# Summing the high and low halves of gathered rows in the same 256 PSUM columns, with three matmuls a chunk

## The chip, the cores and the metric

The kernel runs on one core of one Trainium2 chip. The metric is the device time of one execution in microseconds (us), from three runs of the program before the change: a median of 3571.38 us, between 3570.61 and 3578.31. The profile is of one execution of its own. Its engines are called PE (TensorE matmul), PEld (TensorE weight load), DVE (VectorE), ACT (ScalarE), POOL (GpSimd) and SP (SyncE).

## The reference

One graph layer, then one mixture-of-experts layer, over 12500 nodes of 256 features. The graph has 212500 weighted edges, which come sorted by their target node; a name such as `src` says here which node a row is added to.

```python
h = layernorm(x) @ W
x = x + segment_sum(h[edge_col] * edge_val[:, None], edge_row, 12500) + bias
xn = layernorm(x) * gamma + beta
w = softmax(top2(xn @ Wr + br))          # 2 of 8 experts
x = x + sum over the 2 of  w_e * (gelu(xn @ W1[e] + b1[e]) @ W2[e] + b2[e])
```

## The kernel before

**Stages.** Up to about 780 us of the span the kernel sorts the edges into a list in DRAM and writes h to a table in DRAM. Each row of that table has 512 fp16 values: the high half of h (256 values) and then the low half (what rounding the high half to fp16 lost). From about 780 to 3110 us comes the tile stage, with which the change deals: 98 tiles of 128 nodes. The blocks of the routed experts follow, to 3574 us.

**Units, passes and chunks.** The edge list is cut into units. A unit has 8 chunks of 128 edges. POOL gathers the table rows of a unit with 8 indirect DMAs (line 828) into one of 4 places of `stage`. 232 units are gathered. A tile needs the units from `lo_i[t]` to `end_i[t]`; a unit on the border of two tiles is used by both, so there are 326 passes of a unit through PE, three or four a tile. For each pass DVE builds `target` (lines 1441 to 1454): for each chunk a matrix of 128 edges by 128 nodes with the edge weights, once as a high and once as a low fp16 half.

**PE's loop.** `chunks(b)` adds a tile up in the PSUM bank `psA`. A matmul with the bias starts the group (L1907). A hardware loop (`pe.Fori`, L1910) goes over the tile's passes, with bounds that are loaded from a table and with addresses that depend on the loop's register, so that an instruction for registers stands ahead of each matmul. For each chunk L1916 multiplies high weights with both halves of the rows (512 columns), and L1918 low weights with the high half (256 columns, the same ones as the first 256 of L1916). A tiny matmul (L1921) ends the group and signals `s_agg`.

**DVE's part of a tile.** `step(t)` first builds the targets of the next tile (`ahead`), then runs `epilogue(t)`: it waits for `s_agg`, adds `x` and `psA[:, 0:256]` (L1509), adds `psA[:, 256:512]` (L1511), and normalises the sum into `zb` (L1477 to L1497). PE transposes `zb` (L1936) for the router and the experts.

**What else PE does in a tile.** In the order of its queue after `chunks(t)`: a first layer of a dense expert (`hidden`, L1971), half of a second layer (`expert`, L1988), the transposes of `zb` (L1936), the other half of the second layer, and the router's logits (L1941, L1943). Nothing of this is reordered: each engine runs its list as written.

**Rings.** A place of `stage` is free for unit u when PE is through with unit u - 4 (`s_summed`, which SP turns into `s_room`); `target` has 8 places. `s_add` are semaphores of the last stage, where POOL adds expert rows to the output.

Of the kernel before, what the change touches and what calls it, by code (L numbers as in the profile page):

```python
# [5 lines left out]
def gnn_moe_layer_kernel(  # L6
# [47 lines left out]
    ALU = mybir.AluOpType  # L54
    ACT = mybir.ActivationFunctionType
    ds = bass.ds
    AX = mybir.AxisListType

    P = 128
    N, D = x.shape  # L60
    E = src.shape[0]
    NE, _, HID = W1.shape
    KD = D // P
    KH = HID // P
    NT = -(-N // P)
# [49 lines left out]
    RY = 8  # L115
# [7 lines left out]
    NBL = until[-1]  # L123
# [14 lines left out]
    with ctx:  # L138
        ctx.enter_context(nc.allow_non_contiguous_dma(reason="small constants, one element per row"))

        def sb(name, shape, dt):
            return ctx.enter_context(nc.sbuf_tensor(name, shape, dt))

        def sem(name):
            return ctx.enter_context(nc.semaphore(name))
# [16 lines left out]
        bias_hl = sb("bias_hl", [1, 2 * D], fp16)  # L162
# [3 lines left out]
        one_h = sb("one_h", [1, P], fp16)  # L166
# [14 lines left out]
        xt = [sb(f"xt{i}", [P, D], fp32) for i in range(2)]  # L181
        zb = [sb(f"zb{i}", [P, D], fp32) for i in range(2)]
# [90 lines left out]
        stage = node(fp16, RU * UNIT)  # L273
        target = node(fp16, TR * TGT)
# [20 lines left out]
        yo = blk(fp32, RY, 2, D)  # L295
# [111 lines left out]
        psA, psH, psY, psT, psM = bank[0], bank[2:6], [bank[1], bank[6]], bank[7][:, 0:2 * P], bank[7][:, 2 * P:4 * P]  # L407
# [49 lines left out]
        s_eqq = sem("s_eqq")  # L457
        s_pattern = sem("s_pattern")
        s_rh = sem("s_rh")
        s_spairs = sem("s_spairs")  # L460
        s_digits = sem("s_digits")
        s_digit = sem("s_digit")
        s_made = sem("s_made")
# [20 lines left out]
        s_gat = [sem(f"s_gat{k}") for k in range(RU)]  # L484
        s_gath = sem("s_gath")
        s_rel = sem("s_rel")
        s_pairs = sem("s_pairs")
        s_eq = sem("s_eq")
        s_tgt = sem("s_tgt")
        s_summed = sem("s_summed")  # L490
# [2 lines left out]
        s_x1 = sem("s_x1")  # L493
        s_z = sem("s_z")
        s_own3 = sem("s_own3")
# [39 lines left out]
        s_mlast = sem("s_mlast")  # L535
        s_own = sem("s_own")
        s_wsel = sem("s_wsel")
        s_add = [sem(f"s_add{i}") for i in range(RY)]
        s_zin = [sem(f"s_zin{i}") for i in range(RZ)]
        s_turn = sem("s_turn")  # L540
        s_zT = sem("s_zT")
# [8 lines left out]
        def reached(eng, s, value, gate=True):  # L550

            if isinstance(value, int):
                if value > 0:
                    eng.wait_ge(s, value)
                return
            eng.wait_ge(s, value)
            if gate:
                eng.sem_inc(s_gate, 1)

        NSMALL = 3 * KD + NHC + SB + 2  # L560
        OWN = 11
        OWN3 = OWN + 1
        OFFSET = float(POS // 2 + POS * (POS // 2))

# [29 lines left out]
        def ring_count(j, ring):  # L595
            return j // ring + 1
# [154 lines left out]
        def _(pool):  # L751
# [95 lines left out]
                        in_=zt[:, j % 4, :], in_offset=None).then_inc(s_put[j % 4], 16)  # L847

            def added(n):
                pool.wait_ge(s_add[n % RY], 32 * ring_count(n, RY))  # L850

            def add(n):
                if n == 0:
                    pool.wait_ge(s_ost, 32)
                    for p in range(2):
                        pool.wait_ge(s_xst[p], 16 * len([t for t in routed if t % 2 == p]))
                    pool.wait_ge(s_rows, 2 * NPART)
                if n >= 2:
                    added(n - 2)
                if 1 <= n <= RY or n in until:  # L860
                    added(n - 1)
                elif n > RY:
                    other = pool.value_load(start_i[0:1, n:n + 1], min_val=0, max_val=32)  # L863
                    reached(pool, s_add[(n - 1) % RY], other + 32 * (ring_count(n - 1, RY) - 1))
                pool.wait_ge(s_yo, 2 * (n + 1))
                for a in range(2):
                    pool.indirect_dma_start(  # L867
                        out=out, out_offset=bass.IndirectOffsetOnAxis(ap=ids[:, n % RY, a:a + 1], axis=0),
                        in_=yo[:, n % RY, a, :], in_offset=None, compute_op=ALU.add).then_inc(s_add[n % RY], 16)

            placed = 0
            for n in range(NBL):
# [1 line left out]
                    put(j)  # L874
                placed = puts_before_add(n)
                add(n)
            for k in range(RY):
                pool.wait_ge(s_add[k], 32 * len(range(k, NBL, RY)))

        @block.scalar
# [240 lines left out]
        def _(dve):  # L1122
# [284 lines left out]
            def records(B):  # L1407
                dve.wait_ge(s_spread, BATCH * (B + 1))
                if B >= 4:
# [15 lines left out]
                    dest[:, :, :, 2].unsqueeze(3).to_broadcast([P, BATCH, RQ, RUN]), ALU.add).then_inc(s_posted, 1)  # L1425

            nc.vector.tensor_scalar(ps_pairs, pair_no[:, 0:Q, :].rearrange("p q e -> p (q e)").bitcast(u32), 0, None,
                                    ALU.bitwise_or).then_inc(s_spairs, 1)
            dve.wait_ge(s_spairs, 1)
            for g in range(NGRP):  # L1430
                build(g)
                if g % BATCH == 1 and g > BATCH:
# [66 lines left out]
            def epilogue(t):  # L1499
                dense = t in set_of  # L1500
                c, q = set_of.get(t, (0, 0))
                rows = acc[:, c % 2, q, :] if dense else accr[:, t % 2, :]
                dve.wait_ge(s_agg, t + 1)
                dve.wait_ge(s_xl[t % 2], 16 * (t // 2 + 1))
                if dense and c >= 2:
                    dve.wait_ge(s_ost, 16 * c)
                if not dense:
                    reached(dve, s_xst[t % 2], 16 * len([r for r in routed if r < t and r % 2 == t % 2]))
                nc.vector.tensor_tensor(rows, xt[t % 2][:, :], psA[:, 0:D], ALU.add).then_inc(s_own3, 1)  # L1509
                dve.wait_ge(s_own3, OWN3 * t + 1)  # L1510
                nc.vector.tensor_tensor(rows, rows, psA[:, D:2 * D], ALU.add).then_inc(s_x1, 1)  # L1511
                dve.wait_ge(s_x1, t + 1)
                reached(dve, s_tr, t - 1)
                reached(dve, s_zst[t % 2], 16 * len([r for r in routed if r < t and r % 2 == t % 2]))
                normalise(zb[t % 2][:, :], rows, s_own3, OWN3 * t + 1, twice=True).then_inc(s_z, 1)

            def x_low(t):
                c, q = set_of[t]
# [158 lines left out]
            def step(t):  # L1677
# [7 lines left out]
                if t < NT:  # L1685
                    epilogue(t)
# [32 lines left out]
            for k in range(2):  # L1719
# [4 lines left out]
            nc.vector.memset(xTl[:, 0, :, :].rearrange("p k n -> p (k n)"), 0.0).then_inc(s_clear, 1)  # L1724
            nc.vector.tensor_scalar(ps_pair.bitcast(u32), pair_no[:, :, :].rearrange("p s e -> p (s e)").bitcast(u32), 0,
                                    None, ALU.bitwise_or).then_inc(s_pairs, 1)
            dve.wait_ge(s_pairs, 1)
            ahead(0)
            for t in range(NEX + LAG + 1):
                step(t)  # L1730
# [14 lines left out]
            def block_owners(n):  # L1745
                z = zin[:, n % RZ, :, :]
                dve.wait_ge(s_zin[n % RZ], 16 * ring_count(n, RZ))
                if n >= RY:
                    dve.wait_ge(s_add[n % RY], 32 * (n // RY))
                nc.vector.tensor_copy(ids[:, n % RY, :], z[:, :, D].bitcast(i32))  # L1750
                for k in range(2):
                    ins = nc.vector.scalar_tensor_tensor(mine_w[:, k, :], z[:, :, D + 1 + k], block_e[:, n:n + 1],
                                                         z[:, :, D + 3 + k], ALU.is_equal, ALU.mult)
                ins.then_inc(s_own, 1)
                dve.wait_ge(s_own, n + 1)
                nc.vector.tensor_tensor(wsel[:, n % 4, :], mine_w[:, 0, :], mine_w[:, 1, :], ALU.add).then_inc(s_wsel, 1)
# [23 lines left out]
        def _(pe):  # L1780
# [22 lines left out]
            for b in range(NT):  # L1803
# [5 lines left out]
                if b in step1:  # L1809
# [4 lines left out]
                             stop=True).then_inc(s_firsts, 1)  # L1814

            for i in range(NT // 2):
                pe.wait_ge(s_mask2, 2 * i + 1)
                for k in range(NBK):
# [5 lines left out]
                    for e in range(2):  # L1824
                        nc.tensor.matmul(ps_pos[k][:, 0:BC], before_h[:, :], mask2[:, i % 2, e, cols], start=(e == 0),
                                         stop=False)
                    nc.tensor.matmul(ps_pos[k][:, 0:BC], weigh[0:NT, i:i + 1].to_broadcast([NT, P]), carry[0:NT, cols],
                                     start=False, stop=True).then_inc(s_place, 1)
                if i == 3:
                    pe.wait_ge(s_sums, 1)  # L1830
                    nc.tensor.matmul(ps_tab2[0:B1, 0:1], before_f[0:B1, 0:B1], runs_in[0:B1, NGRP - 1:NGRP], start=True,
                                     stop=True)
                    nc.tensor.matmul(ps_tab2[:, 4:4 + B1], base_b[0:B1, :], before_f[0:B1, 0:B1], start=True,
                                     stop=True).then_inc(s_bases, 1)
                if i == 6:
                    pe.wait_ge(s_moves, 1)
                    nc.tensor.matmul(ps_tab[0:B1, NGRP:2 * NGRP], step_f[0:B1, 0:B1], move[0:B1, :], start=True,
                                     stop=True)
                    nc.tensor.matmul(ps_tab2[:, P:P + NU], ones_h[0:NT, :], over[0:NT, :], start=True,
                                     stop=True).then_inc(s_fins, 1)  # L1840
# [63 lines left out]

            def chunks(b):
                reached(pe, s_x1, b, gate=False)
                nc.tensor.matmul(psA[:, :], one_h[:, :], bias_hl[:, :], start=True, stop=False)  # L1907
                first = pe.value_load(lo_i[0:1, ds(b, 1)], min_val=0, max_val=NU)
                end = pe.value_load(end_i[0:1, ds(b, 1)], min_val=1, max_val=NU + 1)
                with pe.Fori(first, end) as u:  # L1910
                    i = u + b
                    reached(pe, s_gath, u + 1, gate=False)
                    reached(pe, s_tgt, i + 1, gate=False)
                    for c in range(RUN):
                        at, rows = (i % TR) * TGT + (c // 2) * (2 * P) + c % 2, (u % RU) * UNIT + c * (2 * D)
                        nc.tensor.matmul(psA[:, :], target[:, ds(at, P, 2)], stage[:, ds(rows, 2 * D)], start=False,  # L1916
                                         stop=False)
                        last = nc.tensor.matmul(psA[:, 0:D], target[:, ds(at + TGT // 2, P, 2)],  # L1918
                                                stage[:, ds(rows, D)], start=False, stop=False)
                    last.then_inc(s_summed, 1)  # L1920
                nc.tensor.matmul(psA[:, 0:1], zero_h[:, 0:P], zero_h[:, 0:1], start=False,  # L1921
                                 stop=True).then_inc(s_agg, 1)
# [91 lines left out]
            for t in range(NEX + LAG + 1):  # L2014
                i = t - LAG
# [61 lines left out]
                                                stop=(m == KH - 1 and r == 2))  # L2077
                last.then_inc(s_by, 1)

            pe.wait_ge(s_own3, OWN3 * (NT - 1) + 2)  # L2080
            pe.wait_ge(s_rows, 2 * NPART)
            turn(0)
            past = None
# [41 lines left out]
```

## Time and profile before

| what | value |
|---|---|
| time, median of 3 runs | 3571.38 us (3570.61 to 3578.31) |
| the profiled execution | 3576.09 us, of which the span is 3574.3 us |
| PE busy, whole span | 3064.1 us (86%), 20407 matmuls |
| DVE busy | 2422.0 us (68%) |
| POOL busy | 2438.4 us (68%) |
| ACT busy | 1304.1 us (36%) |
| mean granted clock of TensorE | 0.947 of full speed |

How to read it: the busy shares are averages over three stages with different limits. Matmuls are pipelined and their ends are modelled, so that a matmul that is shown as 379 ns long can be followed by the next one 216 ns later; the distance between starts is what counts. POOL's busy time leaves out what lies between two of its DMA instructions.

### The profile page before, as it was taken

What the parts mean: (1) busy time and instruction counts of PE and PEld (TensorE: products, weight loads), DVE (VectorE), ACT (ScalarE), POOL (GpSimd) and SP (SyncE); (2) the same over time, 40 slices, a digit from 0 to 9 for tenths busy, and PEclk for the clock granted to TensorE, in tenths of its full rate; (3) what the DMA queues carried; (4) which work ended last, traced back from release to release, by engine and by line L of the source; (5) the groups of instructions that cost most, each with busy time, mean ns of one, the idle gap of its engine ahead of it and who ended that gap; (6) DMA issues with size and microseconds to landing.
All of it is one profiled execution on the core that took longest, in us unless ns stands there. A gap on an engine that the chain in (4) does not pass through costs nothing. (4 is left out here: it accounts for less than half of the span.)

```text
span 3574.3 us, 76156 instructions
## 1 busy us (share of the span) xinstructions
PE 3064.1 (86%) x20407; PEld 2007.5 (56%) x20407; DVE 2422.0 (68%) x6625; ACT 1304.1 (36%) x2778; POOL 2438.4 (68%) x2468
## 2 busy tenths in 40 slices
PE   6679788816799899999999999999999999999896
PEld 3445455503455555555555555555555555578785
DVE  9599665615666777776777776777767776656563
ACT  1363698800122232322223222323222323256563
POOL 1151277777777777777777777777777777767755
PEclk9899899957899999999999999999999999999998
DMA  4342111113444434343434444444444443666554
GB/s 147 110 136 73 33 34 34 26 41 112 124 116 121 121 108 129 111 127 110 125 115 126 116 122 117 123 118 123 117 121 121 117 122 112 122 180 150 122 93 68
DMA packets 274188, 388.22 MB, mean 109 GB/s; under 512 B 93605, under 2 KB 208874, under 8 KB 273898
## 3 DMA queue, kind: packets, MB, share of 16 engines
q0 software_dynamic: 118496, 275.02, 29.4%
q1 hardware_dynamic: 107640, 68.83, 7.0%
q10 hardware_dynamic: 47764, 40.76, 3.7%
q8 instruction: 152, 2.49, 0.3%
q14 instruction: 136, 1.11, 0.1%
HBM read 318.01 MB, written 66.40 MB: 108 GB/s over the span
## 5 line engine op out<-in xcount | busy, mean ns | idle before, releaser
L828 POOL DMA_INDIRECT area<-h_table,listed x1856 | 1777.8, 958 | 584.3 <-issue 552.9
L1916 PE MATMUL twin<-area 128*128 x2608 | 905.6, 393 | 107.7 <-POOLq L827 58.0
L1918 PE MATMUL twin<-area 128*128 x2608 | 729.6, 280 | 0.0
L1916 PEld LDWEIGHTS twin<-area 128*128 x2608 | 260.6, 100 | 461.8 <-issue 240.5
L1454 DVE TENSOR_TENSOR area<-area,twin 128x1024 f16 x652 | 419.1, 684 | 106.0 <-DVE area L1446 90.1
L1019 ACT ACTIVATE area<-bank,b_t 128x512 f32<-128x512 f32 x256 | 175.9, 687 | 789.7 <-PE bank L1971 476.3
L1971 PE MATMUL bank<-area,w1h 128*128 128x512 f16 x1024 | 305.2, 380 | 0.0
L796 POOL DMA_INDIRECT edge_list<-area,didx x256 | 247.0, 965 | 76.3 <-issue 76.3
L1918 PEld LDWEIGHTS twin<-area 128*128 x2608 | 260.6, 100 | 54.2 <-issue 0.6
L1988 PE MATMUL bank<-w2h,area 128*128 128x256 f16 x1536 | 287.1, 285 | 0.0
L1441 DVE TENSOR_SCALAR twin<-listed x326 | 53.6, 164 | 319.1 <-issue 244.7
L1988 PE MATMUL twin<-w2h,area 128*128 128x256 f16 x1536 | 267.2, 273 | 0.0
L781 POOL TENSOR_TENSOR area<-area 128x256 f16<-128x256 f32 x98 | 71.4, 734 | 284.0 <-ACT area L908 283.6
L1561 DVE TENSOR_TENSOR area<-area 128x512 f16<-128x512 f32 x384 | 244.8, 690 | 22.5 <-ACT area L1021 22.3
L867 POOL DMA_INDIRECT out_dram<-area,ids x114 | 190.7, 1673 | 101.4 <-DMA out_dram<-area,ids 46.1
L1019 ACT ACTIVATE area<-twin,b_t 128x512 f32<-128x512 f32 x128 | 88.0, 687 | 447.2 <-PE twin L1971 256.1
L1004 ACT ACTIVATE xT<-bank,bet,gam 128x128 f32<-128x128 f32 x196 | 78.9, 453 | 426.7 <-PE bank L1936 426.7
L963 ACT ACTIVATE area<-twin 128x512 f16<-128x512 f32 (+1 forms) x448 | 229.5, 567 | 11.8 <-PE twin L1856 11.6
L1446 DVE TENSOR_TENSOR area<-twin,rel 128x1024 f16<-128x1024 f16 x326 | 225.5, 692 | 11.7 <-DVE rel L1443 0.5
L1988 PE MATMUL bank<-w2l,area 128*128 128x256 f16 x768 | 218.8, 285 | 0.0
L1988 PE MATMUL twin<-w2l,area 128*128 128x256 f16 x768 | 209.4, 273 | 0.0
L1856 PE MATMUL twin<-area 128*128 128x512 f16 (+1 forms) x448 | 165.3, 380 | 49.4 <-ACT area L955 35.9
(351 smaller groups left out, 6175.4 us busy)
## 6 DMA issues: line engine op xcount, KB each, us to landing
area<-h_table,listed POOLq DMA_INDIRECT x1856
area<-in_x_dram SPq DMA_DIRECT2D x194, 128.0 KB, 2.1
area<-zs SPq DMA_DIRECT2D x57, 264.0 KB, 3.4
h_table<-area SPq DMA_DIRECT2D x97, 128.0 KB, 1.7
xt<-in_x_dram ACTq DMA_DIRECT2D x97, 128.0 KB
area<-in_L_ffn_W_dram ACTq DMA_DIRECT2D x16, 512.0 KB, 3.8
area<-z_rows SPq DMA_DIRECT2D x50, 132.0 KB, 2.4
out_dram<-area ACTq DMA_DIRECT2D x50, 128.0 KB
```

The source lines that it names most:

```text
L796: pool.indirect_dma_start(out=list_v, out_offset=bass.IndirectOffsetOnAxis(ap=didx[B % 4][:, j, r:r + 1], axis=0), in_=record[:, B % 4, j, ...
L828: pool.indirect_dma_start(out=stage[:, (k % RU) * UNIT + 2 * D * c:(k % RU) * UNIT + 2 * D * (c + 1)], out_offset=None, in_=h_table[:, :], ...
L867: pool.indirect_dma_start(out=out, out_offset=bass.IndirectOffsetOnAxis(ap=ids[:, n % RY, a:a + 1], axis=0), in_=yo[:, n % RY, a, :], in_o ...
L963: nc.scalar.activation(ohs[:, g % 2, PER * j:PER * j + w, :].rearrange("p c s -> p (c s)"), slot(n)[:, 0:w * P], ACT.Exp, scale=SHARP).the ...
L1019: nc.scalar.activation(h32[:, m, :], psD[(i * KH + m) % 3][:, :], ACT.Gelu, scale=1.0 / WSCALE, bias=b1_t[:, e * KH + m:e * KH + m + 1])
L1446: nc.vector.tensor_tensor(equal[:, :, :, :], pair_of.unsqueeze(1).to_broadcast([P, RUN // 2, P, 2]), rel[:, :].rearrange("p (j e) -> p j e ...
L1454: made = nc.vector.tensor_tensor(target[:, ds((i % TR) * TGT + part * (TGT // 2), TGT // 2)].rearrange("p (j s e) -> p j s e", j=RUN // 2, ...
L1561: nc.vector.tensor_tensor(hl[:, i % 2, m, :], h32[:, m, :], hh[:, i % 2, m, :], ALU.subtract).then_inc(s_hl, 1)
L1916: nc.tensor.matmul(psA[:, :], target[:, ds(at, P, 2)], stage[:, ds(rows, 2 * D)], start=False, stop=False)
L1918: last = nc.tensor.matmul(psA[:, 0:D], target[:, ds(at + TGT // 2, P, 2)], stage[:, ds(rows, D)], start=False, stop=False)
L1971: last = nc.tensor.matmul(psD[n_bank % 3][:, :], a, r, start=(k == 0 and n == 0), stop=(k == KD - 1 and n == 2))
L1988: last = nc.tensor.matmul(half_bank(q), a, r[:, e, m, :], start=(m == 0 and n == 0), stop=(m == KH - 1 and n == 2))
```

## The change

PE's sum of high-half rows and its sum of low-half rows go into the same 256 columns. The 512-column matmul of a chunk becomes two of 256 columns, both with the same high weights: one with the high half of the rows and one with the low half. The bias matmul of a tile is split likewise. DVE then has one addition a tile instead of two. Beside that, `s_spairs` is folded into `s_pairs`, and the eight semaphores `s_add` become two.

```diff
-        s_spairs = sem("s_spairs")
+        s_pairs = sem("s_pairs")
...
-        s_add = [sem(f"s_add{i}") for i in range(RY)]
+        s_add = [sem(f"s_add{i}") for i in range(2)]
...
-        OWN3 = OWN + 1
+        OWN3 = OWN
...
             def added(n):
-                pool.wait_ge(s_add[n % RY], 32 * ring_count(n, RY))
+                pool.wait_ge(s_add[n % 2], 32 * ring_count(n, 2))
...
-                    reached(pool, s_add[(n - 1) % RY], other + 32 * (ring_count(n - 1, RY) - 1))
+                    reached(pool, s_add[(n - 1) % 2], other + 32 * (ring_count(n - 1, 2) - 1))
...
-                nc.vector.tensor_tensor(rows, xt[t % 2][:, :], psA[:, 0:D], ALU.add).then_inc(s_own3, 1)
-                dve.wait_ge(s_own3, OWN3 * t + 1)
-                nc.vector.tensor_tensor(rows, rows, psA[:, D:2 * D], ALU.add).then_inc(s_x1, 1)
+                nc.vector.tensor_tensor(rows, xt[t % 2][:, :], psA[:, 0:D], ALU.add).then_inc(s_x1, 1)
...
                 if n >= RY:
-                    dve.wait_ge(s_add[n % RY], 32 * (n // RY))
+                    dve.wait_ge(s_add[n % 2], 32 * ring_count(n - RY, 2))
...
-                nc.tensor.matmul(psA[:, :], one_h[:, :], bias_hl[:, :], start=True, stop=False)
+                for k in range(2):
+                    nc.tensor.matmul(psA[:, 0:D], one_h[:, :], bias_hl[:, k * D:(k + 1) * D], start=(k == 0), stop=False)
...
-                        nc.tensor.matmul(psA[:, :], target[:, ds(at, P, 2)], stage[:, ds(rows, 2 * D)], start=False,
-                                         stop=False)
+                        for k in range(2):
+                            nc.tensor.matmul(psA[:, 0:D], target[:, ds(at, P, 2)], stage[:, ds(rows + k * D, D)],
+                                             start=False, stop=False)
                         last = nc.tensor.matmul(psA[:, 0:D], target[:, ds(at + TGT // 2, P, 2)],
                                                 stage[:, ds(rows, D)], start=False, stop=False)
```

PE's list at the start of a tile's loop, before: the bias matmul, and the first two chunks. `twin` is the name that holds `psA`, `area` holds `target` and `stage`, and `ISA` is an instruction for registers (FUSED_REGOPS in the profile).

```order
L1907 MATMUL twin<-bias_hl,one_h 128x512
L1910 UNCONDITIONAL_BRANCH
L1910 ISA
L1916 ISA x2
L1916 MATMUL twin<-area 128x512
L1918 ISA
L1918 MATMUL twin<-area 128x256
L1916 ISA
```

The same place after the change. The line numbers of the new file are lower by one or two.

```order
L1905 MATMUL twin<-bias_hl,one_h 128x256 x2
L1908 UNCONDITIONAL_BRANCH
L1908 ISA
L1915 ISA x2
L1915 MATMUL twin<-area 128x256
L1915 ISA
L1915 MATMUL twin<-area 128x256
L1917 ISA
L1917 MATMUL twin<-area 128x256
L1915 ISA
```

A chunk had two matmuls and two instructions for registers; it has three of each. The loop has 24 matmuls a pass, where it had 16.

DVE's list at a tile's epilogue, before, from the end of the target loop on:

```order
L1466 COMPARE_AND_BRANCH
L1509 TENSOR_TENSOR area<-xt,twin 128x256
L1511 TENSOR_TENSOR area<-area,twin 128x256
L1477 BN_STATS stats<-area 128x6
L1479 BN_AGGR mv<-stats 128x2
```

And after the change:

```order
L1465 COMPARE_AND_BRANCH
L1508 TENSOR_TENSOR area<-xt,twin 128x256
L1476 BN_STATS stats<-area 128x6
L1478 BN_AGGR mv<-stats 128x2
L1481 TENSOR_SCALAR ve<-mv 128x1
```

One addition is gone, with the wait between the two; what follows keeps its order.

## Rows read from the trace of the kernel before

**Rows 1.** The page: busy time, and the span in 40 slices

```profile
PE 3064.1 (86%) x20407; PEld 2007.5 (56%) x20407; DVE 2422.0 (68%) x6625; ACT 1304.1 (36%) x2778; POOL 2438.4 (68%) x2468
PE   6679788816799899999999999999999999999896
PEclk9899899957899999999999999999999999999998
```

**Rows 2.** Line 828, POOL's gathers: durations, and what its idle time waited for

```profile
L828 POOL DMA_INDIRECT area<-h_table,listed x1856: 940/946/1494, 776.7 to 3132.9; - x186
  issue: 552.9, 1814
  SPq L685: 17.1, 17
  DMA area<-h_table,listed: 11.2, 15
```

**Rows 3.** Waits of PE, 780 to 3110 us: total us, times, longest

```profile
PE bank L1936 <- DVE zb L1497: 113.3, 42, 9.9
PE twin L1916 <- POOLq L827: 58.0, 21, 10.5
```

**Rows 4.** Waits of PE, 1000 to 3100 us

```profile
PE bank L1936 <- DVE zb L1497: 79.4, 35, 6.2
PE twin L1916 <- POOLq L827: 29.0, 16, 3.7
PE twin L1916 <- DVE area L1454: 3.8, 2, 3.3
```

**Rows 5.** Line 1916 alone, by stretch: its matmuls, weight loads, PE clock

```profile
1000.00:1500.00 500.00, 189.46 (x560) 55.12 (x560) 0.98 0.42 118
1500.00:2000.00 500.00, 188.59 (x560) 54.99 (x560) 0.98 0.42 120
2000.00:2500.00 500.00, 190.55 (x560) 55.23 (x560) 0.99 0.42 120
2500.00:3100.00 600.00, 228.82 (x679) 66.70 (x680) 0.98 0.42 120
```

**Rows 6.** Timeline of PEld in two passes of one tile, and its end

```profile
2036.72 0.10 PEld L1916 LDWEIGHTS twin<-area 128*128 x1 [0.49 <-issue]
...
2039.78 0.10 PEld L1916 LDWEIGHTS twin<-area 128*128 x1 [0.66 <-issue]
2039.90 0.10 PEld L1918 LDWEIGHTS twin<-area 128*128 x1
2040.06 0.10 PEld L1916 LDWEIGHTS twin<-area 128*128 x1
2040.21 0.10 PEld L1918 LDWEIGHTS twin<-area 128*128 x1
2040.37 0.10 PEld L1916 LDWEIGHTS twin<-area 128*128 x1
...
2042.48 0.09 PEld L1921 LDWEIGHTS twin<-zero_h 1*128 1x128 f16 x1 [0.32 <-issue]
```

**Rows 7.** Timeline of PE, late in the pass before that

```profile
2038.69 0.38 PE L1916 MATMUL twin<-area 128*128 x1
2038.91 0.27 PE L1918 MATMUL twin<-area 128*128 x1
2039.02 0.38 PE L1916 MATMUL twin<-area 128*128 x1
```

**Rows 8.** Register instructions of lines 1916 and 1918: ns min/median/max

```profile
L1916 PEldq FUSED_REGOPS  x2934: 46/74/179, 788.3 to 3105.8; - x196
L1918 PEldq FUSED_REGOPS  x2608: 46/51/51, 788.7 to 3105.9; - x187
```

**Rows 9.** Line 1511, the DVE addition that goes

```profile
L1511 DVE TENSOR_TENSOR area<-area,twin x98: 420/421/423, 804.5 to 3107.5; 128x256 f32<-128x256 f32 x98
```

**Rows 10.** Timeline of PE at half clock: two chunks

```profile
2019.46 0.63 PE L1916 MATMUL twin<-area 128*128 x1
2019.89 0.42 PE L1918 MATMUL twin<-area 128*128 x1
2020.10 0.63 PE L1916 MATMUL twin<-area 128*128 x1
```

More of the change, by code:

```diff
@@ L486, in gnn_moe_layer_kernel @@
         s_rel = sem("s_rel")
-        s_pairs = sem("s_pairs")
         s_eq = sem("s_eq")
@@ L868, in add @@
                         out=out, out_offset=bass.IndirectOffsetOnAxis(ap=ids[:, n % RY, a:a + 1], axis=0),
-                        in_=yo[:, n % RY, a, :], in_offset=None, compute_op=ALU.add).then_inc(s_add[n % RY], 16)
+                        in_=yo[:, n % RY, a, :], in_offset=None, compute_op=ALU.add).then_inc(s_add[n % 2], 16)
             placed = 0
@@ L876, in _ @@
                 add(n)
-            for k in range(RY):
-                pool.wait_ge(s_add[k], 32 * len(range(k, NBL, RY)))
+            for k in range(2):
+                pool.wait_ge(s_add[k], 32 * len(range(k, NBL, 2)))
         @block.scalar
@@ L1427, in _ @@
             nc.vector.tensor_scalar(ps_pairs, pair_no[:, 0:Q, :].rearrange("p q e -> p (q e)").bitcast(u32), 0, None,
-                                    ALU.bitwise_or).then_inc(s_spairs, 1)
-            dve.wait_ge(s_spairs, 1)
+                                    ALU.bitwise_or).then_inc(s_pairs, 1)
+            dve.wait_ge(s_pairs, 1)
             for g in range(NGRP):
@@ L1514, in epilogue @@
                 reached(dve, s_zst[t % 2], 16 * len([r for r in routed if r < t and r % 2 == t % 2]))
-                normalise(zb[t % 2][:, :], rows, s_own3, OWN3 * t + 1, twice=True).then_inc(s_z, 1)
+                normalise(zb[t % 2][:, :], rows, s_own3, OWN3 * t, twice=True).then_inc(s_z, 1)
             def x_low(t):
@@ L1726, in _ @@
                                     None, ALU.bitwise_or).then_inc(s_pairs, 1)
-            dve.wait_ge(s_pairs, 1)
+            dve.wait_ge(s_pairs, 2)
             ahead(0)
@@ L1915, in chunks @@
                         at, rows = (i % TR) * TGT + (c // 2) * (2 * P) + c % 2, (u % RU) * UNIT + c * (2 * D)
-                        nc.tensor.matmul(psA[:, :], target[:, ds(at, P, 2)], stage[:, ds(rows, 2 * D)], start=False,
-                                         stop=False)
+                        for k in range(2):
+                            nc.tensor.matmul(psA[:, 0:D], target[:, ds(at, P, 2)], stage[:, ds(rows + k * D, D)],
+                                             start=False, stop=False)
                         last = nc.tensor.matmul(psA[:, 0:D], target[:, ds(at + TGT // 2, P, 2)],
@@ L2078, in second_layer @@
                 last.then_inc(s_by, 1)
-            pe.wait_ge(s_own3, OWN3 * (NT - 1) + 2)
+            pe.wait_ge(s_own3, OWN3 * (NT - 1) + 1)
             pe.wait_ge(s_rows, 2 * NPART)
```

## The prediction

> **What bounds the kernel now.** I first read the page's busy row and its slices [rows 1]: PE is at 86%, and its digit is 9 in nearly every slice of the tile stage. That looks like a kernel bound by PE, but matmul spans overlap, so I went to the engine with the steadiest rhythm. POOL's gathers [rows 2] take 946 ns each and run from 776.7 to 3132.9 us: 2356 us for 1856 of them, 1.27 us apart. Of their idle time 553 us is "issue", 0.3 us ahead of each; only some 31 us is waiting for anything else. So POOL never stops: the tile stage now runs at the pace of the gathers. That is 232 units x 10.15 us, or 23.8 us for each of 98 tiles.
>
> Then I asked how far PE is behind that pace. Its waits for others in the stage are 113 us for `zb` and 58 us for gathered rows [rows 3]; from 1000 us on they are 79.4, 29.0 and 3.8 us, 112 us in all [rows 4]. Over the same 2100 us the granted clock is 0.98 to 0.99 [rows 5]. The two levels are 1.2 and 2.4 GHz, so a mean of 0.982 loses 1.8% of 2100 us, 37 us, to stretches at 1.2 GHz. PE's slack from 1000 us on is thus about 112 + 37 = 149 us, 7% of the stretch. PE is nearly a second bound, and how the change alters PE's own time decides.
>
> **What sets the time of a pass on PE.** By the array a chunk takes 0.325 us: the L1916 starts are 0.33 us apart, 0.22 us for 512 columns and 0.11 us for 256 [rows 7]. Eight chunks are 2.60 us. The last pass of a tile is alike: its end is signalled at 2042.48, 2.70 us after its first load, with an issue gap ahead [rows 6].
>
> **The change, part by part.**
> - *Matmuls.* A chunk still streams 768 columns: 0.22 + 0.11 us becomes 3 x 0.11 us [rows 7], nothing on the array. The third weight load, 0.10 us long [rows 6], fits beside a 0.11 us matmul. Cost by the array: 0.
> - *Issue.* A chunk has three groups of register instruction, load and matmul. No row shows the added one. Its nearest rows are L1918's (only one of the two addresses changes, as in the new group): 0.13 us. The bound from above is L1916's 0.15 us; from below, if the array hid all of it that it could, a pass would take the 2.60 us of the array plus its 0.80 us border, 3.40 us, or 0.34 us more. I take 0.129 us: 0.28 + 0.13 = 0.41 us a chunk, against 0.33 us for the array. Issue is now the bound inside the pass too, so nothing is caught up: 8 x 0.41 + 0.80 = 4.09 us a pass, 1.03 us more.
> - *The sum on PE.* From 1000 us on L1916 ran 2359 times [rows 5], 295 passes: 295 x 1.03 = 304 us. The split bias matmul is 98 static instructions, below 10 us in all, hidden while PE's first register loads run; 0.
> - *DVE.* One addition of 0.42 us [rows 9] and its semaphore wait go: 98 x 0.45 = 44 us. It lies between `s_agg` and `zb`, so it can only help where PE waits for `zb`, in 42 of 98 tiles [rows 3].
> - *What the added time first eats.* PE waits for `zb` because DVE, which builds the next tile's targets first, reaches the epilogue late. DVE's work starts at the same point (the logits of the tile before) as PE's chunks, so 3.1 us more of chunks (three passes) and 0.45 us less on DVE shorten each of these waits by 3.5 us. They are 2.3 us on average and at most 6.2 us [rows 4]: I leave 20 of the 79 us. POOL now has spare time, so the waits for rows shrink too, but tiles come in threes and fours of passes and the ring has four places: I leave 10 of the 33 us. The stretches at 1.2 GHz follow PE's idle stretches; with these gone, I give the 37 us back whole.
> - *Sum.* From 1000 us on: 304 - 112 - 37 + 20 + 10 = 185 us. Before 1000 us, 31 passes add 32 us against the 63 us of waits there (113.3 - 79.4 + 58.0 - 29.0, [rows 3, 4]); of these I let 5 us through. In the last stage PE and POOL have the same work. POOL's last gathers now end closer to PE's last chunk, since it waits for room by then: -5 us. By the passes alone that is 185. But the 295 passes include those that follow a wait or a stretch at 1.2 GHz, where issue had run ahead and part of the 1.03 us is hidden: at 1.2 GHz a chunk is 0.64 us on the array [rows 10], and the added group costs nothing. A mean clock of 0.982 means 3.6% of the time at 1.2 GHz; with the passes that follow such a stretch I take 5% of the 304 us: -15 us. So +170 us on the profiled 3576.1 us is 3746 us; the median of the runs is 4.7 us below the profiled one, which gives **3741 us**, 4.8% slower.
> - *Semaphores.* POOL's add n waits for adds n - 1 or n - 2 as before, only counted on two semaphores; the merge of `s_pairs` is one wait at the start. 0.
>
> The page "TensorE: Matmul & The Clock Gate" of the Trainium skill ("Back-to-back issue gap") puts the distance of isolated warm matmuls at N/2.4 + 2.5 ns, 109 ns for 256 columns and 216 ns for 512. The trace agrees where the array is the limit. By that rule a chunk would go from 325 to 327 ns, and the change would cost PE under 1 us a tile; that is the first rival below.
>
> **The rivals.**
> 1. *No change.* Issue of the added group hides behind the array, or is much cheaper than L1918's: PE then adds no more than the bound from below, 0.34 us a pass, 100 us in 295 passes, inside the 149 us of slack; POOL keeps the pace and the saved 44 us of DVE are worth nothing, since DVE isn't the bound. 3571 us. For it: identical columns. Against it: the 3.06 us a pass [rows 6], which the array doesn't explain. Chance 0.06.
> 2. *Faster.* DVE's 0.45 us a tile pulls `zb` forward and the whole loop with it. The place is the `zb` wait, the price at most 44 us, but POOL has only 31 us of waits to give back [rows 2]: 3540 us at best. It decides only if a pass gets longer by less than 0.3 us. Chance 0.04.
> 3. *Issue-bound, as computed.* 3741 us. Chance 0.80.
> 4. *Issue-bound and worse coupled.* PE has no slack left then and POOL some 5% (170 of 3130 us), and they are linked by four places; if each tile of four passes waits about 2 us for rows, one third of 98 tiles add some 65 us: 3806 us. Chance 0.06.
> 5. *Clock.* In a pass the array now streams 2.6 of 4.09 us. If that thins its work enough that the clock falls to 1.2 GHz during chunks, a pass takes 8 x 0.64 + 0.80 = 5.9 us [rows 10], so the 295 passes add another 1.8 us each, some 530 us. If it does so a fifth of the time: +105 us, 3845 us. Slices of the sorting stage show digits of 7 and 8 with a clock of 9 [rows 1], and there PE's matmuls are short too. Chance 0.04.
>
> **How the numbers follow.** The likeliest case is the third. Its own range comes from the issue group: at 0.15 us a pass gains 1.2 us, +50 us in all; if a quarter of the added issue is hidden, -75 us. I widen the upper end a little for the fourth case: 3670 to 3805 us. Faster or slower by over 0.2% (7 us) is about what a measurement of this kernel can tell from no change: slower 0.90 (cases 3 to 5), the same 0.06, faster 0.04.
>
> **What would show it.** In the changed kernel L1915 and L1917 have 7824 matmuls, and their weight loads come 0.13, 0.13 and 0.15 us apart throughout a pass, not only at its start; passes that follow each other are 4.1 us apart. PE's wait for `zb` falls below 30 us; POOL's gathers show waits for SP's `s_room` of over 100 us in all, and end about 170 us later, near 3300 us. The clock of the stage is 0.99 or more. If the loads are 0.11 us apart, the issue term is wrong; if passes take 4.1 us and the stage still ends near 3133 us, the slack was larger than I read it.

## The result, and the profile after

The changed kernel takes 3712.45 us (median of 4 runs, 3706.03 to 3717.68) against 3574.77 us for the kernel before in the same comparison. The ratio is 1.0385, with a 95% interval of 1.0363 to 1.0407: 3.9% slower, 138 us. The forecast was 3741 us, with a range of 3670 to 3805 us. The profiled execution took 3706.03 us, its span 3704.3 us, 130 us more than before.

The page of the changed kernel, its busy row and two of its slice rows, as in [rows 1]:

```profile
PE 3226.7 (87%) x23113; PEld 2242.4 (61%) x23113; DVE 2391.5 (65%) x6527; ACT 1303.6 (35%) x2778; POOL 2446.9 (66%) x2468
PE   6679788636999999999999999999999999999896
PEclk8899899857999999999999999999999999999998
```

PE has 2706 matmuls more (2608 in the chunks, 98 for the bias), and DVE's share fell, but that says nothing yet: PE's digits were 9 before too. The stage shows where the time is. The addition that stays in the epilogue, L1508, in the changed kernel (durations in ns, then the first and the last start):

```profile
L1508 DVE TENSOR_TENSOR area<-xt,twin x98: 407/413/422, 800.8 to 3245.6; 128x256 f32<-128x256 f32 x98
```

From the first tile's epilogue to the last are 2444.8 us, where the addition that went had 804.5 to 3107.5, 2303.0 us [rows 9]: 142 us more. Ahead of the first one the kernel gained 4 us (half a us of it only because the addition that stays is the earlier of the two), and behind the last one it gained 8 us (span less 3245.6, against span less 3107.5), since POOL's last gathers end nearer to PE's last chunk. The sum is the 130 us.

The gathers, and the waits of PE from 1000 to 3100 us, in the changed kernel, as in [rows 2] and [rows 4]:

```profile
L827 POOL DMA_INDIRECT area<-h_table,listed x1856: 940/946/1479, 773.5 to 3261.1; - x186
  issue: 554.6, 1785
  SPq L684: 149.6, 63
  DMA area<-h_table,listed: 5.2, 7
```

```profile
PE twin L1915 <- issue: 101.4, 159, 1.0
PE twin L1915 <- DVE area L1453: 17.2, 27, 0.7
PE twin L1915 <- POOLq L826: 5.4, 8, 0.9
PE bank L1935 <- DVE zb L1496: 2.5, 3, 0.8
```

The roles have changed. A gather takes what it took (946 ns), but POOL now waits 150 us for SP, that is, for room in `stage`, where it waited 17 us. PE's waits for other engines have shrunk from 112 us to 25 us, and less than that is real: the 35 waits put down to DVE's targets and POOL's rows are 0.65 us long on average (17.2 + 5.4 us), as long as the 159 of "issue" (0.64 us). They are the same idle time between two passes, into which another engine's signal happened to fall. What is left is 2.5 us for `zb`; beyond that PE waits for its own instruction stream. Two passes of one tile on PEld show that; the "issue" at 1458.34 is a pass's border, and L1920 ends the tile:

```profile
1458.34 0.23 PEld L1915 LDWEIGHTS twin<-area 128*128 x2 [0.80 <-issue]
1458.60 0.10 PEld L1917 LDWEIGHTS twin<-area 128*128 x1
...
1462.43 0.23 PEld L1915 LDWEIGHTS twin<-area 128*128 x2 [0.80 <-issue]
...
1464.12 0.22 PEld L1915 LDWEIGHTS twin<-area 128*128 x2
1464.37 0.10 PEld L1917 LDWEIGHTS twin<-area 128*128 x1
1464.52 0.22 PEld L1915 LDWEIGHTS twin<-area 128*128 x2
1464.77 0.10 PEld L1917 LDWEIGHTS twin<-area 128*128 x1
...
1465.86 0.09 PEld L1920 LDWEIGHTS twin<-zero_h 1*128 1x128 f16 x1
```

In the middle of a pass a chunk takes 0.40 us (1464.12 to 1464.52), where 768 columns are 0.33 us of array. Passes that follow each other are 4.09 us apart (1458.34 to 1462.43), where they were 3.06 us apart [rows 6]. The last pass of the tile takes 3.43 us to the signal (1462.43 to 1465.86), where it took 2.70 us [rows 6]. This tile is no exception: from 1000 to 3100 us the median of the following passes, by the starts of their first weight loads, is 3.05 us before and 4.09 us after, and that of the last passes 2.71 and 3.43 us. And the clock of the stage, by the rows of L1917 in four stretches (busy time of PE and of PEld with their counts, granted clock, DMA share, GB/s):

```profile
1000.00:1500.00 500.00, 150.67 (x536) 51.81 (x536) 1.00 0.39 113
1500.00:2000.00 500.00, 146.60 (x522) 50.44 (x522) 1.00 0.39 112
2000.00:2500.00 500.00, 146.41 (x522) 50.32 (x521) 1.00 0.38 111
2500.00:3100.00 600.00, 179.32 (x638) 61.58 (x638) 1.00 0.39 113
```

The counts add up to 2218, 277 passes in 2100 us, where the kernel before did 295 [rows 5]: 7.57 us a pass against 7.12. The clock stands at 2.4 GHz all the time, although the array streams for less of a pass than before.

### The profile page after: what moved, and what is told of

It is laid out like the page before. It is cut to its first block and busy times, and to the rows that moved or that the text cites. A ratio compares the mean times of both kernels' runs of the same rounds, so it can differ in the third digit from the quotient of the medians.

```text
span 3704.3 us, 84075 instructions
## 1 busy us (share of the span) xinstructions
PE 3226.7 (87%) x23113; PEld 2242.4 (61%) x23113; DVE 2391.5 (65%) x6527; ACT 1303.6 (35%) x2778; POOL 2446.9 (66%) x2468
## 5 line engine op out<-in xcount | busy, mean ns | idle before, releaser
L1915 PE MATMUL twin<-area 128*128 x5216 | 1073.5, 285 | 161.3 <-issue 111.6
L1915 PEld LDWEIGHTS twin<-area 128*128 x5216 | 506.0, 98 | 452.7 <-issue 227.9
L1917 PE MATMUL twin<-area 128*128 x2608 | 743.2, 285 | 0.1
L1917 PEld LDWEIGHTS twin<-area 128*128 x2608 | 256.0, 98 | 84.6 <-issue 1.8
L1987 PE MATMUL bank<-w2h,area 128*128 128x256 f16 x1536 | 267.2, 273 | 0.0
L1987 PE MATMUL bank<-w2l,area 128*128 128x256 f16 x768 | 209.3, 273 | 0.0
```

The lines of the kernel that those rows point to most:

```text
L1915: nc.tensor.matmul(psA[:, 0:D], target[:, ds(at, P, 2)], stage[:, ds(rows + k * D, D)], start=False, stop=False)
L1987: last = nc.tensor.matmul(half_bank(q), a, r[:, e, m, :], start=(m == 0 and n == 0), stop=(m == KH - 1 and n == 2))
```

## Experiments

All ratios are to the kernel before, measured beside each experiment on the same chip, with a 95% interval. Differences in us between two experiments are between their medians, and can be off by a few us where they ran on different chips.

**1. Is it the common columns or the split?** The kernel before, with only the matmul split:

```diff
-                        nc.tensor.matmul(psA[:, :], target[:, ds(at, P, 2)], stage[:, ds(rows, 2 * D)], start=False,
-                                         stop=False)
+                        for k in range(2):
+                            nc.tensor.matmul(psA[:, k * D:(k + 1) * D], target[:, ds(at, P, 2)],
+                                             stage[:, ds(rows + k * D, D)], start=False, stop=False)
```

> The kernel before, with its 512-column matmul split in two of 256 columns, each half in its own columns of psA; DVE keeps both additions. Issue theory: PE has the instruction stream of the changed kernel, so passes that follow each other are 4.1 us apart and the time is 3715 us or up to 15 us more, since DVE's addition is back. Rival, adding all three matmuls into the same columns is what costs: no such cost here, 3575 us.

Measured: 3716.51 us, ratio 1.0387 (1.0371 to 1.0403). The split alone costs all of it. Its interval and that of the changed kernel (1.0363 to 1.0407) overlap, so what else the change does (the common columns, the addition that goes, the semaphores) is worth at most some 0.3% either way.

**2. A third issue group with next to no columns.** The kernel before, with a matmul of one row and one column between L1916 and L1918:

```diff
+                        nc.tensor.matmul(psA[:, 0:1], zero_h[:, 0:P], stage[0:1, ds(rows + D, 1)], start=False,
+                                         stop=False)
```

> The kernel before, with a third matmul of one column in each chunk (a single row of weights, all zero, a register instruction of its own); it adds zero. Issue theory: the array has next to nothing more to do, yet a chunk has three issue groups, 0.41 us: passes 4.1 us apart, 3700 to 3725 us. Rival, the cost is array time (a third load of 128 rows and 256 columns that don't overlap as read): below 3600 us.

Measured: 3888.77 us, ratio 1.0872 (1.0854 to 1.0889). Neither theory gives that; it is more than twice the cost of the change. A timeline of PE in this run (L1918 is the tiny matmul, L1920 the low weights), and the weight load of the tiny matmul:

```profile
1999.63 0.38 PE L1916 MATMUL twin<-area 128*128 x1
1999.94 0.17 PE L1918 MATMUL twin<-area,zero_h 1*128 x1
2000.04 0.28 PE L1920 MATMUL twin<-area 128*128 x1
2000.16 0.38 PE L1916 MATMUL twin<-area 128*128 x1
...
2000.47 0.09 PEld L1918 LDWEIGHTS twin<-area,zero_h 1*128 1x128 f16 x1 [0.32 <-issue]
```

A chunk takes 0.53 us, and the weight load shows what is different: the load with one row (`1*128`) comes 0.32 us after the end of the load before it, and only together with its own matmul, 0.31 us after the start of the 512-column matmul (2000.16 to 2000.47). A load with 128 rows lies beside the matmul ahead of it. The run tested a second thing beside the issue group, so it doesn't decide; experiments 5 and 6 repeat it with full weights.

**3. The third matmul without its register instruction.** The changed kernel, with the moving operand of its second matmul from a fixed tile of zeros; the low halves of the rows stay out of the sum:

```diff
-                        for k in range(2):
-                            nc.tensor.matmul(psA[:, 0:D], target[:, ds(at, P, 2)], stage[:, ds(rows + k * D, D)],
-                                             start=False, stop=False)
+                        nc.tensor.matmul(psA[:, 0:D], target[:, ds(at, P, 2)], stage[:, ds(rows, D)],
+                                         start=False, stop=False)
+                        nc.tensor.matmul(psA[:, 0:D], target[:, ds(at, P, 2)], no_rows[:, :],
+                                         start=False, stop=False)
```

> The changed kernel, with its second matmul of a chunk fed from a fixed tile of zeros in place of the low halves of the rows, so that this matmul needs no register instruction; the low halves are left out of the sum. Same loads and columns as the changed kernel. Issue theory: a group without its register instruction costs 0.08 us in place of 0.13, a chunk 0.36 us, passes 3.7 us apart; 3590 to 3625 us. Rival, load and columns are the cost: 3710 us, as the changed kernel.

Measured: 3572.63 us, ratio 0.9987 (0.9977 to 0.9996). The whole cost is gone, with the same loads, the same columns and the same 24 matmuls a pass. It is below what was expected, because that sum charged 0.08 us to the load and the matmul themselves. The time alone doesn't say that they are free, since a small cost would vanish in PE's slack; the passes do, 3.03 us apart here (2003.32 to 2006.35). A timeline of PEld at the start of a pass in this run (L1918 is the matmul without a register instruction):

```profile
2003.32 0.10 PEld L1916 LDWEIGHTS twin<-area 128*128 x1 [0.38 <-issue]
2003.34 0.10 PEld L1918 LDWEIGHTS twin<-no_rows,area 128*128 x1
2003.45 0.10 PEld L1920 LDWEIGHTS twin<-area 128*128 x1
2003.60 0.10 PEld L1916 LDWEIGHTS twin<-area 128*128 x1
...
2006.35 0.10 PEld L1916 LDWEIGHTS twin<-area 128*128 x1 [0.51 <-issue]
```

The added load starts 0.02 us after the one before it, and the next chunk starts 0.28 us after this one, as without the third matmul [rows 6]. The register instructions themselves follow each other after 0.15 and 0.13 us in turn, as in the kernel before, with one load and matmul more between two of them; in the changed kernel three of them come 0.16, 0.12 and 0.12 us apart. So the 0.13 us belong to a register instruction with what hangs on it, and not to a load and a matmul. It lasts 46 to 51 ns; what fills the rest of its 0.13 us no run shows.

**4. DVE's addition alone.** The kernel before without its second addition; the products with the low halves stay out of the sum:

```diff
-                nc.vector.tensor_tensor(rows, xt[t % 2][:, :], psA[:, 0:D], ALU.add).then_inc(s_own3, 1)
-                dve.wait_ge(s_own3, OWN3 * t + 1)
-                nc.vector.tensor_tensor(rows, rows, psA[:, D:2 * D], ALU.add).then_inc(s_x1, 1)
+                nc.vector.tensor_tensor(rows, xt[t % 2][:, :], psA[:, 0:D], ALU.add).then_inc(s_x1, 1)
```

> The kernel before without its second addition on DVE, so that the products with the low halves of the rows stay out of the sum; PE is unchanged. Theory that POOL's gathers set the pace: within 0.3% of before, 3565 to 3575 us, and POOL's rhythm as before. Rival, DVE's 0.45 us a tile pull the loop along: 3530 us.

Measured: 3577.15 us, ratio 1.0001 (0.9989 to 1.0013). Worth nothing here. PE's wait for `zb` is shorter, 64.3 us from 1000 to 3100 us, against 79.4 us [rows 4], and its wait for gathered rows longer:

```profile
PE bank L1934 <- DVE zb L1497: 64.3, 33, 6.1
PE twin L1914 <- issue: 42.1, 147, 0.4
PE twin L1914 <- POOLq L827: 38.2, 17, 4.9
PE twin L1914 <- DVE area L1454: 14.2, 4, 3.9
```

The 15 us that come off one wait come back in the others (29.0 to 38.2 us for rows, 3.8 to 14.2 us for targets), as they would where POOL sets the pace.

**5 and 6. A tiny third matmul with full weights, with and without a register instruction.** The kernel before, with a matmul of one column and 128 rows of zero weights; its column's address comes from a register in one run and is fixed in the other:

```diff
+                        nc.tensor.matmul(psA[:, 0:1], no_w[:, :], stage[:, ds(rows + D, 1)], start=False, stop=False)
```

```diff
+                        nc.tensor.matmul(psA[:, 0:1], no_w[:, :], no_w[:, 0:1], start=False, stop=False)
```

> The kernel before, with a third matmul of one column a chunk that has full weights (128 rows of zeros, so that it loads like the others), and whose one column has an address from a register instruction; it adds zero. Register theory: the added instruction is what costs, 0.13 us a chunk; passes that follow each other 4.1 us apart, 3700 to 3730 us, as in the split kernel. Rival, the one-row weights of the earlier tiny matmul were only a case of a general cost of each load and matmul: 3800 us or more.

> The same third matmul of one column with full weights, but its column has a fixed address, so that no register instruction is added. Register theory: passes stay near 3.1 us apart, 3570 to 3590 us. Rival, a third load and matmul cost time by themselves: over 3620 us.

Measured: 3715.95 us, ratio 1.0393 (1.0376 to 1.0411), with the register instruction, and 3580.20 us, ratio 1.0005 (0.9995 to 1.0014), without. One register instruction a chunk, beside a matmul of a single column, costs as much as the whole change. A chunk of each on PEld; first the run with the register instruction:

```profile
2002.28 0.10 PEld L1918 LDWEIGHTS twin<-area 128*128 x1 [0.83 <-issue]
2002.41 0.10 PEld L1920 LDWEIGHTS twin<-area,no_w 128*128 128x128 f16 x1
2002.54 0.10 PEld L1921 LDWEIGHTS twin<-area 128*128 x1
2002.70 0.10 PEld L1918 LDWEIGHTS twin<-area 128*128 x1
```

And the run without it:

```profile
2006.19 0.10 PEld L1918 LDWEIGHTS twin<-area 128*128 x1
2006.29 0.10 PEld L1920 LDWEIGHTS twin<-no_w 128*128 128x128 f16 x1
2006.51 0.10 PEld L1921 LDWEIGHTS twin<-area 128*128 x1
2006.54 0.10 PEld L1918 LDWEIGHTS twin<-area 128*128 x1
```

The first takes 0.42 us a chunk, with three steps of 0.13, 0.13 and 0.16 us, the second 0.35 us, with the array as the limit. In the stretch shown for the second, passes come even 2.80 us apart, because the register instructions had run ahead while PE worked at 1.2 GHz (2001.1 to 2004.5 us). Over the stage their median is 3.05 us, as before, and 4.09 us in the first.

**7 and 8. Seven gathers a unit.** The kernel before and the changed kernel, each with one gather less for each unit; the eighth chunk takes the seventh's rows:

```diff
-                for c in range(RUN):
+                for c in range(RUN - 1):
                     if c == RUN // 2 and not (isinstance(u, int) and u == 0):
...
-                        at, rows = (i % TR) * TGT + (c // 2) * (2 * P) + c % 2, (u % RU) * UNIT + c * (2 * D)
+                        at, rows = (i % TR) * TGT + (c // 2) * (2 * P) + c % 2, (u % RU) * UNIT + min(c, RUN - 2) * (2 * D)
```

> The kernel before with seven gathers a unit in place of eight; the eighth chunk takes the rows of the seventh, so the sums aren't the reference's. PE and DVE have the same work (one register instruction a pass has less in it). Theory that the gathers set the pace of before and PE and DVE are close behind: faster by 40 to 130 us, 3450 to 3535 us. Rival, PE sets the pace already: 3570 us.

> The changed kernel with seven gathers a unit, as in the run before it; two of its 24 matmuls a pass share their addresses, so a pass has one register instruction less, worth up to 0.15 us, 45 us in all. Theory that PE sets the pace of the changed kernel: 3640 to 3700 us, so that the change costs at least 150 us here too. Rival, gathers and PE hold each other up: it gains as much as the kernel before does.

Measured: 3504.69 us, ratio 0.9796 (0.9780 to 0.9812), for the kernel before, and 3661.11 us, ratio 1.0239 (1.0222 to 1.0256), for the changed one. Less POOL work helps the kernel before by 73 us. POOL then waits 240.8 us for room (`SPq L685`), and PE and DVE are the next bound, close behind: 232 gathers fewer at 1.27 us each would have given 295 us. The changed kernel gains 51 us, and nearly all of it through the register instruction that a pass has less (24 in place of 25): its following passes come 3.93 us apart in place of 4.09, its last ones take 3.34 us in place of 3.43, 45 us in all. The fewer gathers by themselves are worth next to nothing there, so POOL no longer sets its pace. The kernel before keeps its 17 register instructions a pass, one of them shorter, and its following passes shrink by only 0.02 us. So the 156 us between the two are too little as the cost of the change without POOL as the limit; by these passes it would be some 40 us more.

**9. What the addition is worth where POOL isn't the limit.** Experiments 7 and 4 together:

> The kernel before with seven gathers a unit and without DVE's second addition (both edits tried singly before). It shows what the addition is worth where POOL isn't the pace. Theory: PE waits for zb in some 40 tiles and gets back 0.45 us in each; 15 to 30 us below the kernel with seven gathers alone. Rival, the addition is free there too: the same time.

Measured: 3481.30 us, ratio 0.9722 (0.9706 to 0.9737), 23 us below experiment 7, and the intervals don't overlap. The addition has a price, about half of the 44 us that DVE spends on it, once gathers don't hide it.

**10. The same time on the array instead of in the issue.** The kernel before, with 512 columns also for the low weights:

```diff
-                        last = nc.tensor.matmul(psA[:, 0:D], target[:, ds(at + TGT // 2, P, 2)],
-                                                stage[:, ds(rows, D)], start=False, stop=False)
+                        last = nc.tensor.matmul(psA[:, :], target[:, ds(at + TGT // 2, P, 2)],
+                                                stage[:, ds(rows, 2 * D)], start=False, stop=False)
```

> The kernel before, with the low weights multiplied with both halves of the rows (512 columns in place of 256, a product that the reference's precision does without): a chunk has 0.11 us more on the array and no instruction more. Theory, array time and issue time lie beside each other and the longer one counts: a chunk 0.43 us on the array, issue 0.28; passes that follow each other 3.5 us apart, 0.45 us more, and the last pass of a tile 0.85 us more, 170 us in all against a slack of 150 us: 3580 to 3640 us, a third or less of what the same 0.11 to 0.13 us cost as issue. Rival, any 0.11 us a chunk on PE costs the same as the change: 3700 us.

Measured: 3622.74 us, ratio 1.0122 (1.0106 to 1.0138). A third of the change's cost for 0.11 us a chunk on the array, against 0.13 us in the issue. In this run PE's waits from 1000 to 3100 us are 19.4 us for `zb` and next to nothing else:

```profile
PE bank L1936 <- DVE zb L1497: 19.4, 20, 3.0
PE twin L2007 <- DVE area L1579: 0.8, 4, 0.2
PE twin L1916 <- issue: 0.3, 1, 0.3
```

The 0.3 us of "issue" show that the array now hides the stream of instructions in full, pass borders included: passes come 3.45 us apart, which is 8 x 0.43 us.

## Why the prediction was right, point by point

- **What bounds the kernel before: right.** POOL's gathers set the pace (experiments 4 and 7), with PE and DVE close behind (7 and 9). The 23.8 us for a tile are a slip: 2356 us over 98 tiles are 24.0 us, and nothing hangs on it.
- **The array's cost of the change is nothing: right.** Experiment 3 has the same loads and columns at the time of before. "TensorE: Matmul & The Clock Gate" of the Trainium skill ("Back-to-back issue gap") gives N/2.4 + 2.5 ns as the isolated gap at the full clock, 109 ns for a 256-column matmul. In experiment 3 the trace agrees, with loads 0.11 us apart; in the changed kernel a register instruction stands ahead of each matmul, and a chunk takes 0.40 us.
- **The issue term: the right size, with the wrong thing inside.** A chunk was forecast at 0.41 us and took 0.40 us, a following pass at 4.09 us and took 4.09 us. But I had charged the 0.13 us to register instruction, load and matmul together, and experiment 3 was forecast at 3590 to 3625 us for that reason. The runs give it to the register instruction (5 against 6). The same page of the Trainium skill ("Wait — 56ns, not 53.3ns?") says that matmuls and weight loads go straight to the engine, past the sequencer. Experiment 3 agrees: such a load starts 0.02 us after the one before it.
- **"The last pass of a tile is alike": wrong, 27 us of the miss.** Before, the array and not the issue ended a tile's last pass, so the first 0.3 us of added issue were free there: 2.70 to 3.43 us, +0.73 in place of +1.03. The "issue gap" of 0.32 us that the prediction saw ahead of L1921 is the load waiting for the array: by the trace, the branch that leaves the loop had ended 0.35 us earlier (median of the 98 tiles), where it is 0.05 us in the changed kernel. From 1000 us on the 295 passes hold about 89 last ones (98 tiles of 326 passes), so the term is 206 x 1.03 + 89 x 0.73 = 277 us, 27 us below the 304 us that I summed.
- **What the added time eats: right in kind, 27 us too cautious.** Of 112 us of waits 30 were to stay. The rows after the change list 25, but 22.6 of them are pass borders, which the 4.09 us already hold; some 3 us stayed. The stretches at 1.2 GHz went away, as forecast.
- **Around the stage: right in sign.** The early tiles took under 1 us (forecast 5 us), and the tail gave back 8 us where 5 were forecast. The gathers end at 3261.1 us, 128 us later, where 170 were forecast.
- **The sum: inside the range, partly by errors that cancel.** From 1000 us on it has 185 - 15 = 170 us, and 141 were measured (first load of the 32nd pass, near 1010 us, to the signal of the last tile: 2094.1 us before, 2235.3 us after). With the two corrections of 27 us it would be 116 us, 25 us too little. The terms that could hold these 25 us are the 37 us that the clock was to give back and the 15 us of issue that was to be hidden; no run separates them, and that stays open.
- **DVE's saving is worth nothing here: right** (experiment 4, with PE unchanged). The "faster" rival was out by its own condition, a pass longer by less than 0.3 us; it got 1.03 us longer.
- **The clock: right.** 1.00 in the stage; the rival of a falling clock is out. So is that of PE and POOL holding each other up: 5.4 us of waits for rows, and in experiment 8 the missing gathers bring almost nothing.

## What to carry to other kernels

Split a matmul inside a hardware loop only after counting instructions: with addresses that depend on the loop's register each matmul brings a register instruction of its own, here 0.13 us in PE's stream, while one without it came almost for free as long as the array had room. Compare the distance of weight loads at the start of a burst (the issue's pace) with their distance in its middle (the array's pace): as long as the first is the shorter one, the difference is the room that is left, and one more register instruction can use it up. An "issue" gap alone doesn't say that issue is the limit: at the end of a tile it was a load that waited for the array. And ask of an operation that is saved who waits for it: 44 us of DVE work were worth nothing behind POOL's gathers, and 23 us without them.

## What the runs showed of the hardware that was not expected

A weight load with a single row did not lie beside the full-sized matmul ahead of it. In experiment 2 such a load and its one-column matmul took a chunk to 0.53 us, where the same matmul with 128 rows of weights and its register instruction took 0.42 us (experiment 5): 173 us for the whole kernel. The one-row load that ends each tile behaves alike. It starts 0.20 us after the start of the 256-column matmul ahead in the kernel before, and 0.31 us after that of the 512-column one in experiment 10 (medians), each time about 0.09 us more than the columns take. Whether the number of rows, its change from the matmul ahead, or something else in that load keeps it back wasn't tried, and stays open.

And two matmuls in a row with the same weights still have a load each: in the changed kernel PEld has as many instructions as PE, 23113.
